# Another ramp for a four-layer graph kernel: first weights, then the first nodes graph by graph, with four warm-up products

## The chip, the cores and the metric

The kernel runs on all 8 cores of one Trainium2 chip. The time is the device time of the slowest core in microseconds (us). A run's profile gives each core's span, from its first to its last instruction, and the clock that TensorE (PE) was granted. The other engines are VectorE (DVE), ScalarE (ACT), GpSimd (POOL) and SyncE (SP), which issues every DMA.

## The reference, cut to what matters

128 graphs of 128 nodes with 256 features go through four graph layers; each layer's output is added to its input and normalised over the features.

```
x = layernorm(x + relu([x, (adj @ x) / degree] @ W0.T))              # layer 0
x = layernorm(x + softmax(q . (adj @ k) / 16) * (x @ Wv))            # layer 1
x = layernorm(x + hypergraph(layernorm(relu(hypergraph(x)))) + x)    # layer 2, incidence = adj != 0
x = layernorm(x + relu(sum_k  T^k x @ Wk + bk))                      # layer 3, three hops
```

What matters here is the first of them: it needs the turned nodes `xT`, the turned adjacency `adjT` and the two halves of `W0` (`wa` for a node itself, `wb` for its neighbours), so these are the first tiles that any product can use. The hypergraph layer needs `incT`, a 0/1 mask made from `adjT`, and its product `mixer`.

## The kernel before, in words

Each core takes 16 graphs as 8 pairs; a pair is the unit of every task, and a task is written `name:pair`. For an accurate product each operand is split into a rounded high part (ACT) and a remainder (POOL or DVE), and three TensorE products are summed (`three`, L804: lines L806, L807, L808). So a product of a pair with a weight (`neighbors`, `self`) is 2 graphs x 2 halves x 3 = 12 TensorE instructions of 256 columns, and it can start only when nodes and weight are loaded, rounded and split.

Nothing decides the order of the work at run time. Each engine has a string with all its tasks in their order (PE_ORDER, DVE_ORDER, ACT_ORDER, POOL_ORDER, SP_ORDER) and carries them out strictly in it; a task waits on semaphores for what it needs, and whatever is queued behind it on that engine waits too. In PE_ORDER the number behind the @ is the PSUM bank. The UNIT_ strings give buffers to tiles.

The tasks at the start, which the change touches, with their lines:

- SP: `load_adjT:0` (L558), `load_xT:0` (L554, both graphs of the pair, 256 KB), `load_wb`, `load_wa` (L610), `load_adj:0`, `load_xT:1`, then vectors, nodes, masks and adjacencies of later pairs.
- POOL: it writes constants, the identity matrix last (L649), and then takes up its tasks: `split_xT` (L681), `split_adjT` (L685), `split_mixer` (L691) and others.
- PE: it waits for the identity matrix (L788), multiplies it WARM_UPS = 8 times by itself into bank 0 (L791; a float32 product is two instructions in the trace), and then starts `mixer:0` (L958), `neighbors:0`, `self:0`, `aggregate:0`, `neighbors:1`.
- ACT: `round_adjT:0` (L1131), `scale_inc:0` (L1213, L1215), `round_first_b:0`, `round_first_a:0` (L1125, one graph of `xT` each), `copy_mixer:0` (L1222, waits for `mixer:0`), `round_mixer:0` (L1172), `round_wb:0`, `round_wa:0` (L1097), `round_xT:1` (L1119), `round_xwb:0` (L1138, waits for `neighbors:0`).
- DVE: `count_edges:0` (L1442), `split_first_b:0`, `split_first_a:0` (L1563), `make_dn:0`, `split_wb:0` (L1320), `sum_degree:0`, `split_wa:0` (L1316), `split_xwb:0` (L1358).

The end is the same in both versions: PE's last tasks are `hop_zero:7` and the two halves of the last pair's hop, and DVE and POOL normalise that pair one graph after the other.

Of the kernel before, what the change touches and what calls it, by code (L numbers as in the profile page):

```python
# [12 lines left out]
P = 128  # L13
PAIR = 2
GROUP = 2

WARM_UPS = 8
# [5 lines left out]
PE_ORDER = """  # L23
    mixer:0@0 neighbors:0@1 self:0@2 aggregate:0@3 neighbors:1@4 neighbors:2@5 neighbors:3@6 aggregate:1@7 aggregate:2@0
    self:1@1 self:2@3 self:3@2 aggregate:3@4 mixer:1@5 mixer:2@6 mixer:3@7 neighbors:4@1 neighbors:5@0 neighbors:6@3
    aggregate:4@5 make_g:0@6 neighbors:7@1 flip_x1:0@7 aggregate:5@0 mixer:4@3 self:4@4 self:5@2 aggregate:6@5 mixer:5@6
    keys:0@1 flip_x1:1@7 make_scores:0@3 weigh:0@4 mixer:6@6 mixer:7@1 keys:1@3 flip_x1:2@7 self:6@4 self:7@6 weigh:1@0
    aggregate:7@2 flip_x1:3@3 keys:2@1 spread:1@5 values:0@7 keys:3@4 gather_w:1@0 weigh:2@2 flip_x1:4@5 values:1@3
    flip_x1:5@1 weigh:3@6 keys:4@0 make_bias:0@7 values:2@4 weigh:4@2 keys:5@5 make_mean:0@3 spread:3@1 weigh:5@0 values:3@7
    mix:0@6 mix:1@2 spread:5@5 values:4@3 gather_w:3@0 hidden_a:0@1 hidden_b:0@6 gather_w:5@5 hidden_b:1@2 flip_x1:6@0  # L30
    hidden_a:1@1 flip_h_b:0@4 flip_h_a:0@5 flip_x1:7@6 values:5@7 keys:6@3 keys:7@0 flip_h_b:1@1 weigh:6@2 flip_h_a:1@6
    mix:2@7 weigh:7@3 project:0@5 hidden_b:2@4 spread:7@0 mix:3@6 hidden_a:2@7 project:1@2 gather_w:7@3 convolve:0@1
    hidden_b:3@5 hidden_a:3@0 flip_h_b:2@6 mix:4@7 mix:5@4 flip_h_a:2@1 values:6@3 flip_h_b:3@2 values:7@0 convolve:1@5
    project:2@6 flip_x3:0@7 flip_h_a:3@3 hidden_a:4@4 hop_two_a:0@1 hidden_a:5@0 mix:6@5 hidden_b:4@2 hidden_b:5@6
    flip_x3:1@7 hidden_b:6@3 flip_h_a:4@4 flip_h_b:4@0 flip_h_b:5@5 hidden_a:6@2 hop_two_a:1@6 mix:7@7 convolve:2@4
    flip_h_a:5@0 hop_two_b:0@2 hidden_a:7@5 hop_two_b:1@3 flip_h_a:6@7 flip_h_b:6@4 hidden_b:7@0 project:3@5
    spread_scores:0@7 flip_h_b:7@4 project:4@0 flip_h_a:7@7 spread_scores:1@1 project:5@2 convolve:3@3 convolve:4@6
    project:6@5 project:7@4 convolve:5@0 gather_one_a:0@1 gather_one_a:1@7 gather_one_b:0@2 gather_one_b:1@3 convolve:6@6
    hop_one:0@5 convolve:7@4 flip_x3:2@0 flip_x3:3@6 flip_x3:4@5 hop_zero:0@1 hop_two_b:2@2 hop_two_a:2@4 hop_one:1@0
    hop_two_b:3@1 gather_zero:0@6 spread_scores:2@5 hop_two_a:3@0 hop_two_a:4@2 hop_two_b:4@4 spread_scores:3@3 hop_zero:1@7  # L40
    spread_scores:4@5 gather_zero:1@6 hop_zero:2@3 gather_one_b:2@0 gather_one_a:2@1 flip_x3:5@2 hop_one:2@4
    gather_one_b:3@5 gather_one_b:4@7 hop_two_a:5@6 hop_two_b:5@3 hop_one:3@2 spread_scores:5@4 gather_one_a:3@0
    gather_one_a:4@1 gather_zero:2@3 hop_one:4@6 hop_one:5@4 gather_one_b:5@2 gather_one_a:5@3 flip_x3:6@6 flip_x3:7@0
    hop_zero:3@5 gather_zero:3@1 hop_two_b:6@7 hop_two_a:6@4 hop_two_a:7@2 gather_zero:4@3 spread_scores:6@6 hop_two_b:7@0
    hop_zero:4@5 hop_zero:5@1 spread_scores:7@6 hop_one:6@4 gather_one_b:6@7 gather_one_a:6@0 gather_zero:5@2 hop_one:7@5
    gather_one_b:7@6 gather_one_a:7@3 hop_zero:6@1 gather_zero:6@4 hop_zero:7@0 zero_a:7@7 zero_b:7@5"""
# [264 lines left out]
def graph_layers(nc, nodes, nodes_t, w0, wqk, wv1, w1, w2, wk, wk_two, wv3, vectors_in, b1, b2, ab, bk, out):  # L311
    PAIRS, _, _ = nodes.shape
    N = P
# [10 lines left out]
    with ctx:  # L324
# [1323 lines left out]
```

## Time and profile before

| what | us |
|---|---|
| time, 3 runs: median (lowest to highest) | 210.47 (210.45 to 210.73) |
| the profiled execution's own time | 210.57 |
| its span on the slowest core (core 7) | 208.8 |
| spans of the 8 cores | 206.5 to 208.8 |
| PE busy on that core | 195.8 (94%) |
| DVE, ACT, POOL busy | 160.4, 146.5, 146.8 |
| chain of waits: share of PE, DVE | 91%, 5% |

The time is that of the whole execution and is 1.8 us longer than the slowest core's span. Times in the rows are counted from a core's own first instruction. PE instructions are pipelined: in a timeline the distance from one start to the next is the pace, and the printed length of one is longer than that.

### The profile page before, as it was taken

To read this page: it belongs to the slowest core of one execution; us is meant where nothing else is said; L and a number is where in the kernel's file an instruction comes from. 1 tells how busy PE (TensorE), PEld (TensorE's weight loads), DVE (VectorE), ACT (ScalarE), POOL (GpSimd) and SP (SyncE) were. 2 spreads that over 40 slices of the span, in tenths; PEclk is the share of its full clock that TensorE was granted. 3 is DMA by queue.
4 is the path that set the end of the run, shared out by engine and by line. 5 is a ranking of instruction groups with operands and counts; after the bars stand their busy time and mean duration, and the time that the engine had idled before them with its cause. 6 is when DMAs were issued, how large, how long until landed. Compare 5 with 4: busy or idle time off the path is not lost.

```text
span 208.8 us, 4768 instructions; the slowest of 8 cores (206.5 to 208.8 us)
## 1 busy us (share of the span) xinstructions
PE 195.8 (94%) x1505; PEld 188.9 (90%) x1505; DVE 160.4 (77%) x527; ACT 146.5 (70%) x322; POOL 146.8 (70%) x259
## 2 busy tenths in 40 slices
PE   4599999999999999999999999999999999999940
PEld 4599999999999988999899889999999999999930
DVE  1527467887558599985899789986599995998994
ACT  5438989999992798755883984385339977757522
POOL 5268999999999989169584930287957494765783
PEclk9999999999999999999999999999999999999995
DMA  4899984768200000000000000001000023011004
GB/s 129 235 284 291 240 212 109 214 138 245 81 25 5 0 2 3 0 0 3 2 2 3 0 0 0 5 0 39 16 0 3 0 82 99 27 55 50 23 27 151
DMA packets 10260, 14.61 MB, mean 70 GB/s; under 512 B 1398, under 2 KB 5884, under 8 KB 10236
## 3 DMA queue, kind: packets, MB, share of 16 engines
q1 hardware_dynamic: 10236, 14.31, 24.2%
q8 instruction: 12, 0.20, 0.4%
q14 instruction: 12, 0.10, 0.2%
HBM read 12.21 MB, written 2.10 MB: 69 GB/s over the span
## 4 chain that ended last, share of the span: by engine, by line
PE 91%; DVE 5%; POOL 1%; issue 1%; ACT 1%; POOLq 0%
PE bank L806 24%; PE bank L808 23%; PE bank L807 23%; PE bank L927 4%; PE bank L968 3%; PE bank L826 3%; PE bank L987 3%; PE bank L958 2%; PE bank L791 2%; PE bank L1037 1%; PE bank L836 1%; DVE y_out L1536 1%; DVE stats L1373 1%; DVE y_out L1546 0%; DVE y_out L1553 0%
## 5 line engine op out<-in xcount | busy, mean ns | idle before, releaser
L806 PE MATMUL bank<-w_hi,units_split 128*128 128x256 f32 (+1 forms) x160 | 51.5, 322 | 2.3 <-DVE w_lo L1320 2.3
L808 PE MATMUL bank<-w_hi,units_split 128*128 128x256 f32 (+1 forms) x160 | 49.8, 311 | 0.0
L807 PE MATMUL bank<-w_lo,units_split 128*128 128x256 f32 (+1 forms) x160 | 49.7, 311 | 0.0
L806 PEld LDWEIGHTS bank<-w_hi,units_split 128*128 128x128 f32 x160 | 31.3, 196 | 3.6 <-DVE w_lo L1320 2.6
L808 PEld LDWEIGHTS bank<-w_hi,units_split 128*128 128x128 f32 x160 | 31.2, 195 | 1.5
L807 PEld LDWEIGHTS bank<-w_lo,units_split 128*128 128x128 f32 x160 | 31.3, 196 | 1.0
L737 POOL TENSOR_TENSOR rstd<-variance_eps,minus_half 128x2 f32<-128x2 f32 x39 | 27.3, 700 | 3.1
L1148 ACT ACTIVATE units_middle<-units_middle,offset,rstd 128x256 f32<-128x256 f32 x48 | 26.0, 594 | 3.2 <-POOL offset L740 3.0
L1358 DVE TENSOR_TENSOR units_split<-bank,units_split 128x512 fp32r<-128x512 f32 x32 | 21.7, 684 | 7.1 <-ACT units_split L1138 6.7
L1373 DVE BATCH_NORM_STATS2 stats<-units_middle 128x6 f32<-128x256 f32 x48 | 17.4, 410 | 2.7 <-POOL units_middle L761 2.7
L806 PE MATMUL bank<-wk_hi,units_split 128*128 128x256 f32 x64 | 18.4, 288 | 0.0
L807 PE MATMUL bank<-wk_lo,units_split 128*128 128x256 f32 x64 | 18.0, 282 | 0.0
L808 PE MATMUL bank<-wk_hi,units_split 128*128 128x256 f32 x64 | 18.0, 281 | 0.0
L1172 ACT ACTIVATE units_split<-units_middle 128x512 fp32r<-128x512 f32 x16 | 10.1, 631 | 7.9 <-DVE units_middle L1485 5.6
L713 POOL TENSOR_TENSOR units_split<-units_middle,units_split 128x512 fp32r<-128x512 f32 x8 | 10.4, 1304 | 7.3 <-ACT units_split L1172 7.2
L691 POOL TENSOR_TENSOR units_split_half<-units_narrow,units_split_half 128x256 fp32r<-128x256 f32 x8 | 5.9, 738 | 13.1 <-ACT units_split_half L1172 13.1
L806 PE MATMUL bank<-units_split,units_split_half 128*128 128x256 f32 x48 | 14.3, 299 | 0.2 <-POOL units_split L713 0.2
L767 POOL TENSOR_TENSOR units_middle<-units_middle,b_all 128x512 f32<-128x512 f32 x8 | 10.2, 1289 | 5.8 <-ACT units_middle L1228 5.8
L735 POOL TENSOR_TENSOR mean_minus<-moments,minus_one 128x2 f32<-128x2 f32 x31 | 6.5, 211 | 10.7 <-DVE moments L1381 10.5
L1138 ACT ACTIVATE units_split<-bank 128x512 fp32r<-128x512 f32 x16 | 9.5, 597 | 6.4 <-PE bank L968 3.8
L808 PE MATMUL bank<-units_split,units_split_half 128*128 128x256 f32 x48 | 13.7, 285 | 0.0
L807 PE MATMUL bank<-units_split,units_split_half 128*128 128x256 f32 x48 | 13.7, 284 | 0.0
(177 smaller groups left out, 668.2 us busy)
## 6 DMA issues: line engine op xcount, KB each, us to landing
xT_in<-in_nodes_t SPq DMA_DIRECT2D x8, 256.0 KB, 7.0
x_in<-in_nodes SPq DMA_DIRECT2D x8, 256.0 KB, 4.1
out<-y_out SPq DMA_DIRECT2D x7, 256.0 KB, 2.0
adjT_in<-in_nodes_t SPq DMA_DIRECT2D x8, 128.0 KB, 6.7
adj_in<-in_nodes_t SPq DMA_DIRECT2D x8, 128.0 KB, 6.7
masks_in<-in_nodes SPq DMA_DIRECT2D x8, 128.0 KB, 5.8
adj_c<-in_nodes_t SPq DMA_DIRECT2D x8, 128.0 KB, 3.5
units_wide<-in_w SPq DMA_DIRECT2D x2, 512.0 KB, 4.4
```

What stands on the lines that cost most here:

```text
L713: pool.tensor_tensor(flat(of(hop_lo, t)), flat(of(hop_whole, t)), flat(of(hop_hi, t)).bitcast(F32), ALU.subtract)\
L737: last = pool.tensor_tensor(rstd[:, norm, t.pair], variance_eps[:, norm, t.pair], minus_half[:], ALU.pow)
L767: pool.tensor_tensor(of(x2_twice, t), of(x2_twice, t), b2_all[:].unsqueeze(1).broadcast_to([P, PAIR, F]), ALU.add)\
L806: pe.matmul(dst, rows[0], columns[0], start=start, stop=False)
L807: pe.matmul(dst, rows[0], columns[1], start=False, stop=False)
L808: return pe.matmul(dst, rows[1], columns[0], start=False, stop=stop)
L927: last = pe.matmul(bank[:, b * N:(b + 1) * N], of(keysT, t)[:, c, b], whole[:, c, b], start=c == 0, stop=c == FC - 1)
L1138: act.activation(as_row(of(dst, t)), bank_of(source, t)[:, 0:width], ACT.Copy)\
L1148: last = act.activation(x, x, ACT.Identity, bias=offset[:, norm, t.pair, b:b + 1], scale=rstd[:, norm, t.pair, b:b + 1])
L1172: act.activation(flat(of(hi, t)), flat(of(full, t)), ACT.Copy).then_inc(S[task], 1)
L1358: dve.tensor_tensor(as_row(of(lo, t)), bank_of(source, t)[:, 0:width], as_row(of(hi, t)).bitcast(F32), ALU.subtract)\
L1373: last = dve.bn_stats(stats[:, norm, t.pair, b], of(NORMED[norm], t)[:, b])
```

## The change

The kernel's arithmetic is unchanged; what changes is the start and the written order of all tasks.

- The first DMAs are `load_wb`, then the first pair's nodes in two DMAs of 128 KB, one per graph (`load_first_a`, `load_first_b`), then `load_adjT:0`, `load_wa`, `load_xT:1`. Each half has its own semaphore, and `round_first_a` and `round_first_b` wait for their own half.
- PE warms up on a tile of zeros (`warm`) that POOL writes first of all, with 4 products and not 8, and waits for the identity matrix only afterwards.
- The orders and the buffers of all engines are written anew. `neighbors:0` now comes ahead of `mixer:0`; `make_bias:0` moves forward to the start; `load_two` moves back behind `load_x:2`.
- `keep_warm` is added, but its list is empty and no order names it.

The core of the diff:

```diff
-WARM_UPS = 8
+WARM_UPS = 4
 PE_ORDER = """
-    mixer:0@0 neighbors:0@1 self:0@2 aggregate:0@3 neighbors:1@4 neighbors:2@5 neighbors:3@6 aggregate:1@7 aggregate:2@0
+    neighbors:0@0 mixer:0@1 aggregate:0@2 self:0@3 make_bias:0@4 neighbors:1@5 self:1@6 neighbors:2@7 neighbors:3@0
...
 DVE_ORDER = """
-    count_edges:0 invert_count:0 split_first_b:0 split_first_a:0 make_dn:0 split_wb:0 sum_degree:0 split_wa:0
-    invert_degree:0 split_xwb:0 count_edges:1 add_x1:0 count_edges:2 count_edges:3 count_edges:4 split_xwb:1 split_xwb:2
+    split_wb:0 split_first_a:0 split_first_b:0 count_edges:0 invert_count:0 split_xwb:0 split_wa:0 make_dn:0 sum_degree:0
+    split_bias:0 count_edges:1 invert_degree:0 invert_count:1 copy_bias:0 count_edges:2 add_x1:0 invert_count:2 split_xwb:1
...
 ACT_ORDER = """
-    round_adjT:0 scale_inc:0 round_first_b:0 round_first_a:0 copy_mixer:0 round_mixer:0 round_wb:0 round_wa:0 round_xT:1
-    round_xwb:0 round_xT:2 round_xT:3 scale_agg:0 round_adjT:1 round_adjT:2 round_xwb:1 round_adjT:3 round_adjT:4
+    round_wb:0 round_first_a:0 round_first_b:0 round_adjT:0 round_xwb:0 scale_inc:0 round_wa:0 copy_mixer:0 round_xT:1
+    round_mixer:0 round_bias:0 round_xT:2 round_adjT:1 scale_agg:0 round_xT:3 round_adjT:2 scale_inc:1 round_xwb:1 relu_x1:0
...
 POOL_ORDER = """
-    split_adjT:0 split_mixer:0 floor_degree:0 split_xT:1 split_xT:2 mask_adj:0 split_xT:3 split_adjT:1 split_adjT:2
+    split_adjT:0 split_xT:1 floor_degree:0 split_xT:2 split_adjT:1 split_xT:3 mask_adj:0 split_mixer:0 split_adjT:2
+    mask_adj:1 floor_degree:1 split_adjT:3 floor_degree:2 split_adjT:4 split_wv:0 sum_x1:0 split_xT:4 split_xT:5 root_x1:0
...
 SP_ORDER = """
-    load_adjT:0 load_xT:0 load_wb:0 load_wa:0 load_adj:0 load_xT:1 load_vectors:0 load_xT:2 load_masks:0 load_xT:3 load_ab:0
+    load_wb:0 load_first_a:0 load_first_b:0 load_adjT:0 load_wa:0 load_xT:1 load_bias:0 load_adj:0 load_xT:2 load_adjT:1
...
+            def load_first(b, task):
+                def go(t):
+                    sp.dma_start(graph_of(xT_in(t), b), graph_of(nodes_t[t.pair][:, XT:XT + FC * PAIR * N], b)).then_inc(LOADED[task], 16)
+                return go
...
         def _(pool):
+            pool.memset(warm[:], 0.0).then_inc(warm_zeroed, 1)
             pool.memset(ident[:, :], 0.0).then_inc(zeroed, 1)
...
+            pe.wait_ge(warm_zeroed, 1)
+            for _ in range(WARM_UPS):
+                pe.matmul(banks[0][:, 0:P], warm[:], warm[:], start=True, stop=True)
             pe.wait_ge(zeroed, 11)
-            for _ in range(WARM_UPS):
-                pe.matmul(banks[0][:, 0:P], ident[:, :], ident[:, :], start=True, stop=True)
...
             def round_first(b, task):
                 def go(t):
-                    landed(act, xT_loaded, t)
+                    act.wait_ge(LOADED[("load_first_a", "load_first_b")[b]], 16)
```

## Rows read from the trace of the kernel before

**Rows 1.** The page, busy time of each engine on core 7
```profile
PE 195.8 (94%) x1505; PEld 188.9 (90%) x1505; DVE 160.4 (77%) x527; ACT 146.5 (70%) x322; POOL 146.8 (70%) x259
```
**Rows 2.** The cores: span and mean granted TensorE clock
```profile
core 0: 207.8 us, clock 0.977
...
core 3: 206.5 us, clock 0.990
...
core 7: 208.8 us, clock 0.987
```
**Rows 3.** Waits of PE, core 7: line, released by, us in total, times, longest
```profile
PE bank L791 <- POOL ident L649: 2.7, 1, 2.7
PE bank L806 <- DVE w_lo L1320: 2.3, 1, 2.3
PE bank L806 <- POOL units_split L713: 0.2, 1, 0.2
```
**Rows 4.** Timeline of the start, core 7: start us, us, engine line operation
```profile
1.16 0.42 SPq L554 DMA_DIRECT2D xT_in<-in_nodes_t  x1
...
2.69 3.79 PE L791 MATMUL bank<-ident 128*128 128x128 f32 x16 [2.69 <-POOL ident L649]
...
4.03 0.68 ACT L1215 ACTIVATE units_inc<-units_narrow,edge_inv 128x128 f32<-128x128 f32 x2
...
4.62 0.71 ACT L1125 ACTIVATE units_split<-xT_in 128x256 fp32r<-128x256 f32 x2
...
5.05 0.76 DVE L1563 TENSOR_TENSOR units_split<-xT_in,units_split 128x256 fp32r<-128x256 f32 x2 [1.16 <-ACT units_split L1125]
...
6.27 1.07 PE L958 MATMUL bank<-units_inc,units_narrow 128*128 128x129 f32 x4
...
7.37 0.39 ACT L1222 ACTIVATE units_narrow<-bank 128x256 f32<-128x256 f32 x1 [2.04 <-PE bank L958]
...
8.11 1.13 ACT L1097 ACTIVATE w_hi<-units_middle 128x512 fp32r<-128x512 f32 x2
...
8.76 0.79 DVE L1320 TENSOR_TENSOR w_lo<-units_middle,w_hi 128x512 fp32r<-128x512 f32 x1 [0.42 <-ACT w_hi L1097]
...
10.63 1.28 POOL L681 TENSOR_TENSOR units_split<-xT_in,units_split 128x512 fp32r<-128x512 f32 x1
...
12.57 0.60 ACT L1138 ACTIVATE units_split<-bank 128x512 fp32r<-128x512 f32 x1 [2.20 <-PE bank L808]
```
**Rows 5.** Timeline of PE, core 7: starts 12 instructions apart, and one between
```profile
9.61 0.58 PE L806 MATMUL bank<-w_hi,units_split 128*128 128x256 f32 x1 [2.27 <-DVE w_lo L1320]
...
12.33 0.41 PE L806 MATMUL bank<-w_hi,units_split 128*128 128x256 f32 x1
...
15.53 0.32 PE L806 MATMUL bank<-units_split,units_split_half 128*128 128x256 f32 x1
...
15.93 0.29 PE L806 MATMUL bank<-w_hi,units_split 128*128 128x256 f32 x1
...
17.37 0.28 PE L806 MATMUL bank<-w_hi,units_split 128*128 128x256 f32 x1
```
**Rows 6.** Windows, core 0: stretch, busy of five engines, PEclk, DMA share, GB/s
```profile
9.60:11.00 1.40, 1.40 (x10) 1.40 (x11) 1.04 (x3) 0.54 (x1) 0.58 (x1) 0.87 0.83 293
...
11.00:14.00 3.00, 3.00 (x16) 3.00 (x16) 1.17 (x5) 1.74 (x4) 2.32 (x2) 0.50 0.92 255
...
14.00:15.00 1.00, 1.00 (x10) 1.00 (x9) 0.00 (x0) 0.01 (x1) 1.00 (x3) 0.98 0.91 279
```
**Rows 7.** The same view, core 3
```profile
11.00:14.00 3.00, 3.00 (x25) 2.82 (x24) 1.19 (x5) 1.91 (x4) 2.38 (x3) 1.00 0.99 310
```
**Rows 8.** DMA issues, cores 0, 6 and 7: first nodes, KB, us to landing
```profile
xT_in<-in_nodes_t SPq DMA_DIRECT2D x1, 256.0 KB, 5.3
...
xT_in<-in_nodes_t SPq DMA_DIRECT2D x1, 256.0 KB, 4.9
...
xT_in<-in_nodes_t SPq DMA_DIRECT2D x1, 256.0 KB, 2.6
```

More of the change, by code:

```diff
@@ L15 @@
 GROUP = 2
-WARM_UPS = 8
+WARM_UPS = 4
+KEEP_WARM = ()
 BANKS = 8
@@ L23 @@
 PE_ORDER = """
-    mixer:0@0 neighbors:0@1 self:0@2 aggregate:0@3 neighbors:1@4 neighbors:2@5 neighbors:3@6 aggregate:1@7 aggregate:2@0
[L25 to L38, printed above, removed]
@@ new lines @@
+    aggregate:1@1 aggregate:2@4 mixer:1@2 mixer:2@3 aggregate:3@5 self:2@7 self:3@0 mixer:3@1 neighbors:4@6 neighbors:5@4
+    make_g:0@2 flip_x1:0@7 neighbors:6@3 neighbors:7@1 values:0@6 keys:0@4 aggregate:4@2 flip_x1:1@7 mixer:4@5 mixer:5@3
+    mixer:6@0 make_scores:0@1 self:4@2 mixer:7@7 keys:1@5 weigh:0@4 weigh:1@1 aggregate:5@3 self:5@0 spread:1@7 flip_x1:2@5
+    self:6@2 aggregate:6@4 self:7@1 keys:2@3 flip_x1:3@0 aggregate:7@7 weigh:2@5 gather_w:1@4 values:1@2 keys:3@3
+    flip_x1:4@7 values:2@0 flip_x1:5@4 weigh:3@5 values:3@6 keys:4@1 keys:5@2 weigh:4@3 spread:3@7 make_mean:0@5 weigh:5@4
@@ L786, in _, with keep_warm @@
         def _(pe):
+            pe.wait_ge(warm_zeroed, 1)
+            for _ in range(WARM_UPS):
+                pe.matmul(banks[0][:, 0:P], warm[:], warm[:], start=True, stop=True)
             pe.wait_ge(zeroed, 11)
-            for _ in range(WARM_UPS):
-                pe.matmul(banks[0][:, 0:P], ident[:, :], ident[:, :], start=True, stop=True)
+            def keep_warm(t):
+                for _ in range(KEEP_WARM[t.pair]):
+                    pe.matmul(bank_of("keep_warm", t)[:, 0:P], warm[:], warm[:], start=True, stop=True)
             def wait_split(name, t):
@@ L797, in take @@
             def take(t, task):
-                if BEFORE[task, t.pair]:
+                if BEFORE[task, t.pair] and BEFORE[task, t.pair][0] != "keep_warm":
                     user, pair = BEFORE[task, t.pair]
@@ L1079, in zero_graph @@
                 return go
-            run(PE_ORDER, dict({"self": self_product}, zero_a=zero_graph(0, "zero_a"), zero_b=zero_graph(1, "zero_b"), make_g=make_g, make_mean=make_mean, make_scores=make_scores,
+            run(PE_ORDER, dict({"keep_warm": keep_warm, "self": self_product}, zero_a=zero_graph(0, "zero_a"), zero_b=zero_graph(1, "zero_b"), make_g=make_g, make_mean=make_mean, make_scores=make_scores,
                 neighbors=neighbors, aggregate=aggregate,
```

215 lines of the change are left out of this document (114 added, 101 removed).

## The prediction, made before the change was run

> **What bounds the kernel now.** I read the page's busy times first, then the waits of PE, then the timeline of the first 18 us, and last the cores and their clocks side by side. PE is busy for 195.8 of 208.8 us [rows 1]. Its waits are three: 2.7 us for the identity matrix before the warm-up, 2.3 us before `neighbors:0`, and 0.2 us at one other place [rows 3]. So from the moment `neighbors:0` starts, at 9.61, until the last product PE works without a gap, and what follows its last product is the same in both versions. The span of a core is therefore: the start of PE's dense work, plus what is lost while its clock is low, plus a constant. Only the first two can be changed at the start of the kernel.
>
> The clock has to be read from the pace. On core 7 twelve products of 256 columns take 12.33 - 9.61 = 2.72 us at first and 17.37 - 15.93 = 1.44 us later [rows 5]: 1.2 GHz against 2.4 GHz. The slow pace lasts until about 15.7 (the product at 15.53 is the one between both), so 6.1 us ran at half speed and 3.1 us were lost. The clock column of core 7 doesn't show it; the pace does. Core 0 had the high clock when its dense work began at 9.6 and lost it: 0.87 over 1.4 us, 0.50 over 3.0 us, 0.98 over 1.0 us [rows 6] make 0.36 + 3.0 + 0.04 = 3.4 us at half speed, 1.7 us lost. Core 3 stayed high, with 25 products in the stretch in which core 0 had 16 [rows 6, 7], and lost nothing. The spans agree with it: 208.8 - 9.6 - 3.1 = 196.1, 207.8 - 9.6 - 1.7 = 196.5 and 206.5 - 9.6 - 0 = 196.9 [rows 2]. The constant is 196.5 within 0.4, and the slowest core is the one with the worst clock.
>
> What sets 9.61? The chain is: warm-ups until 6.48, `mixer:0` behind them until 7.34, `copy_mixer:0` at 7.37, `round_wb` at 8.11 behind it on ACT, `split_wb` at 8.76, done 9.55 [rows 4]. The data was there long before: on core 7 the first nodes landed 2.6 us after their issue at 1.16, so at 3.8; on core 0 after 5.3, at 6.5, and on core 6 after 4.9, at 6.1 [rows 4, 8]. Those 2.7 us between the cores cost nothing today, because the warm-ups cover them.
>
> **The change, part by part.**
>
> The start of `neighbors:0` (call it S). It needs `wb` and graph a, both rounded and split. `wb` is the first DMA, of 256 KB; graph a ends at 384 KB in the queue, exactly where the whole of `xT:0` ended before (128 + 256 KB). I take the old landing for it; the spread over the cores is the bound. From landing to product: `round_first_a` 0.4, `split_first_a` 0.4 [rows 4], 0.15 for the hand-overs, so S is the landing + 0.95. On core 0 that is 7.45, on core 6 7.0. On core 7 `wb` decides: landed by 3.8, when 384 KB were there, and 3.5 by my estimate for 256 KB; round 0.55, `split_wb` 0.8, then 0.4 for `split_first_a` behind it on DVE: S = 5.3. PE then starts 2.1 to 4.3 us earlier than the old 9.6.
>
> The new wait behind it. ACT now has `round_xwb:0` ahead of `scale_inc:0`. `round_xwb:0` waits for `neighbors:0`, and queued behind it are `scale_inc:0`, `round_wa`, `copy_mixer:0` and `round_xT:1`. PE's second task, `mixer:0`, waits for `scale_inc:0`. By the old rows ACT starts `round_xwb:0` 12.57 - 9.61 = 2.96 us after `neighbors:0` at the low clock, is through the queue slot 0.5 later, and `scale_inc:0` takes 0.8 [rows 4]. So `mixer:0` starts at S + 2.96 + 0.5 + 0.8 + 0.05 = S + 4.3, and PE stands still for about 1.6 us ahead of it. From there on I find no further wait: `aggregate:0` needs `split_xwb:0` (DVE, S + 4.2), `self:0` needs `split_wa` (1.3 after `mixer:0`, while `mixer:0` and `aggregate:0` cover it), `neighbors:1` needs `round_xT:1` and its 1.28 us on POOL [rows 4], done about 3.4 us after `mixer:0` starts, and is wanted after 4.7 at the low clock, 2.6 at the high one (a wait of 0.8 on a core with a good clock, which isn't the slowest).
>
> So dense work starts at D = S + 4.3: 9.6 on core 7, 11.3 on core 6, 11.7 on core 0. What is left to do then is less than before: `neighbors:0` is done (1.44 at full clock), `mixer:0` isn't (half of its 1.07, 0.5): 0.95 us less. This is all that the earlier start of PE brings, because the gap hands the rest back.
>
> Change of a core's span = (D - old start) - 0.95 + the change of its clock loss. Core 7: 0.0 - 0.95 = -0.95, so 207.85. Core 0: 2.1 - 0.95 = +1.15, so 208.95 with its old loss of 1.7. Core 6, with D at 11.3, loses up to 0.75 if its dense work began at 9.6 as well.
>
> The clock. Before, PE had 3.8 us of warm-up and 1.07 us of `mixer:0` in one piece, and then 2.3 us of rest. After, it has about 1.9 us of warm-up (half of 3.79), a rest until S, `neighbors:0` for 2.7 us, a rest of 1.6 us, and then dense work. No piece before D is as long as the old one, so I expect no core to enter the dense work with a high clock for sure. The loss on a core then lies between the 1.7 of core 0 and the 3.1 of core 7 [rows 5, 6], nothing tells which, and the slowest of the four late cores (two of them in rows 8) decides. I take 2.3 for it: core 0 comes to 207.8 + 1.15 + 0.6 = 209.55. The bounds are 208.95 and 210.35 for this core.
>
> A rule of the Trainium skill bears on this: "TensorE: Matmul & The Clock Gate", section "What's actually happening", has it that low is the default of the clock and that activity releases it. By that rule halving the warm-up gives up something, and each core would pay the full 3.1; this is the third rival below. The trace agrees only in part: with eight warm-ups core 7 was at the low pace at 9.61 all the same [rows 5], and core 0 lost its high clock after the rest [rows 6].
>
> Four warm-ups less and the earlier warm-up: worth nothing by themselves, as they are over before S, where before they were on the chain until 6.48. The extra DMA (two issues of 0.42 for one, 0.4 us of SP time) is ahead of nothing urgent but `adjT:0` and `wa`, which are wanted at S + 3.5 and later; if `adjT:0` landed late it would cost what it is late, between 0 and 1. Its pieces of 512 bytes have no row; between 0 and 0.5 us on S. Everything after the start is reordered too. PE's work is the same, and the old order shows 0.2 us of waits in 190 us, the new one can't beat that by more than 0.2; upward I allow one `split_xT` (1.28 us) for a task of PE that comes before its operand. I take 0.
>
> **Sum.** Slowest span 209.5 (core 0 or another late one), plus the 1.8 between span and time of the profiled execution (210.57 - 208.8): 211.3. The profiled execution is 0.1 above the median of 210.47, which I neglect.
>
> **Rivals.**
>
> First: the late cores aren't late. If all cores get their first 384 KB as core 7 did, D is 9.6 everywhere, and the slowest core is one with a loss of 3.1: 208.8 - 0.95 = 207.85, a time of 209.6, faster. It decides from a landing of graph a at 4.9: below it D stays under 10.1 and core 7's kind is ahead of the median by more than 0.4. For it: core 7 landed at 3.8. Against it: 6.5 and 6.1 on cores 0 and 6 with the same queue ahead. Chance 0.28. The Trainium skill, "HBM Reference", section "Specifications (TRN2)", says that two cores of a pair that stream together get about the same share each; by that no core would lag and this rival would hold. The landings of rows 8 don't agree with it.
>
> Second: it evens out. The landing is at 5 to 5.5 on the slowest, or clock losses at their lower end: D of 10.6 gives 208.8 + 1.0 - 0.95 = 208.85, a time of 210.6. Chance 0.20.
>
> Third: the full clock loss meets the latest core: 207.8 + 1.15 + 1.4 = 210.35, a time of 212.1. Chance 0.12.
>
> Fourth: the new order has a wait of its own after the start (`make_scores` is now wanted while `load_two` is issued only after `make_g`; or POOL is late with a `split_xT`): 1.3 us on top, 212.6. Chance 0.05. My forecast itself, 210.9 to 211.9: chance 0.35.
>
> **How the numbers follow.** A measurement of this kernel tells a change from none at about 0.2%, 0.4 us. Faster: the first rival, 0.28. Same: the second, 0.20. Slower: forecast and third and fourth, 0.52. The range goes from the first rival, 209.5, to the third with a little room, 212.4. The forecast's own range is 210.9 to 211.9.
>
> **What would show it.** `neighbors:0` at 5 to 7.5 and a first wait of PE until then; a second wait of PE, on ACT's L1215, of about 1.6 us ahead of L958; L958 at about 9.6 on the early cores and beyond 11 on the late ones, with spans in that order; the slow pace still there after 11; no other wait of PE above 0.3 us. The prediction is wrong if the late cores start `mixer:0` before 10.5, if the high clock is held from the start on most cores, or if PE shows a wait of over 1 us after 20.

## The result: slower by 1.15%, more than forecast, and not where it was forecast

| | before | after |
|---|---|---|
| time, median of 4 | 210.60 | 213.37 |
| ratio, 95% interval | | 1.0115 [1.0086, 1.0145] |
| the profiled execution's own time, its span | 210.57, 208.8 | 213.83, 212.0 |
| spans of the 8 cores | 206.5 to 208.8 | 208.5 to 212.0 |

The forecast was 211.3 with a range up to 212.4. (An execution of any of these kernels now and then takes some 20 us more, whatever the code, as one of the four of the kernel after did, 234.26 us; the ratios leave those out, the medians don't, and without it the median after is 212.91.) The kernel before was timed again beside each group of experiments, so times of different groups are compared by their ratios: it took 210.68 beside e1 to e4, 210.84 beside e5 to e8, 210.95 beside e9 to e12, 210.46 beside e13 to e15 and 210.78 beside e16.

The kernel after, the page: busy time on core 7, and the shares of the chain that ended last. They answer to [rows 1].

```profile
PE 196.5 (93%) x1497; PEld 188.0 (89%) x1497; DVE 163.4 (77%) x527; ACT 145.1 (68%) x322; POOL 147.0 (69%) x260
...
PE 81%; DVE 12%; DMA 2%; issue 2%; ACT 2%; POOLq 0%; SPq 0%; POOL 0%; DVEq 0%; ACTq 0%
```

PE does the same work (1497 instructions instead of 1505, four warm-up products of two each fewer). DVE does the same 527 instructions and takes 3.0 us more for them: a first hint. The chain had 91% of PE and 5% of DVE before.

The kernel after, waits of PE on core 7 (released by; us in total, times, longest), beside [rows 3]:

```profile
PE bank L827 <- DVE units_split L1586: 4.0, 1, 4.0
PE bank L979 <- ACT units_inc L1238: 1.4, 1, 1.4
PE bank L805 <- POOL warm L649: 1.0, 1, 1.0
PE bank L827 <- DVE units_split L1381: 0.5, 1, 0.5
PE bank L827 <- POOL units_split L727: 0.2, 1, 0.2
PE bank L1008 <- ACT units_wide L1256: 0.2, 1, 0.2
```

The first two are the start as forecast: PE waits for graph a, and then 1.4 us before `mixer:0`. The third is the wait for the tile of zeros, and the last three are in the body.

The kernel after, timeline of core 7: start us, us, engine, line. Each row answers to one of [rows 4, 5].

```profile
6.03 0.42 ACT L1148 ACTIVATE units_split<-xT_in 128x256 fp32r<-128x256 f32 x1 [2.03 <-DMA xT_in<-in_nodes_t]
...
7.04 0.55 PE L827 MATMUL bank<-w_hi,units_split 128*128 128x256 f32 x1 [3.99 <-DVE units_split L1586]
...
10.79 0.68 ACT L1238 ACTIVATE units_inc<-units_narrow,edge_inv 128x128 f32<-128x128 f32 x2
...
11.53 1.23 PE L979 MATMUL bank<-units_inc,units_narrow 128*128 128x129 f32 x4 [1.36 <-ACT units_inc L1238]
...
16.61 0.38 PE L827 MATMUL bank<-w_hi,units_split 128*128 128x256 f32 x1
...
203.75 0.28 PE L829 MATMUL bank<-units_split,units_split_half 128*128 128x256 f32 x1
```

The kernel before, its last product on the same core:

```profile
200.71 0.28 PE L808 MATMUL bank<-units_split,units_split_half 128*128 128x256 f32 x1
```

Read three distances from it. `neighbors:0` starts at 7.04 and `mixer:0` at 11.53. `neighbors:1`, the first product behind which both versions have the same work left but for one small product, starts at 16.61; before it was 15.93 [rows 5]. So the new start costs this core 0.68 us. From there to the last product it is 203.75 - 16.61 = 187.14; in the kernel before the last product starts at 200.71, 184.78 after `neighbors:1`. The body costs 2.36, and another 0.16 lies behind the last product (8.25 for 8.09). Together 3.2, which is 212.0 - 208.8. Three quarters of the loss are in the part of which the prediction said "I take 0". The body is longer on every core: from `neighbors:1` to the last product it takes 184.78 to 184.86 us on the eight cores before and 186.9 to 187.6 after. This execution was also the slowest of the three comparable ones; in the other two, 212.90 and 212.91 us, the slowest span was 211.1, 2.3 above the 208.8 of the kernel before, and a body's loss of 2.1 to 2.7 accounts for nearly all of that.

Where in the body? The kernel after, the chain of waits near the end (start, us, what):

```profile
164.70 0.44 PE bank L847 x4
180.36 0.89 DVE y_out L1567 x2
181.27 1.75 DVE y_out L1569
```

The kernel before, where DVE takes over the same chain:

```profile
196.67 0.41 DVE stats L1373
```

The kernel after, timeline rows of POOL and DVE at two places, and a third for comparison:

```profile
168.92 1.29 POOL L727 TENSOR_TENSOR units_split<-units_middle,units_split 128x512 fp32r<-128x512 f32 x1 [2.79 <-ACT units_split L1195]
...
168.95 1.80 DVE L1569 SCALAR_TENSOR_TENSOR y_out<-y_out,units_middle 128x512 f32<-128x512 f32 x1
...
181.19 1.28 POOL L727 TENSOR_TENSOR units_split<-units_middle,units_split 128x512 fp32r<-128x512 f32 x1 [1.26 <-ACT units_split L1195]
...
181.27 1.74 DVE L1569 SCALAR_TENSOR_TENSOR y_out<-y_out,units_middle 128x512 f32<-128x512 f32 x1
...
186.03 0.36 PE L827 MATMUL bank<-w_two_hi,units_split 128*128 128x258 f32 x1 [0.53 <-DVE units_split L1381]
...
186.37 1.30 POOL L727 TENSOR_TENSOR units_split<-units_middle,units_split 128x512 fp32r<-128x512 f32 x1
...
186.40 0.68 DVE L1559 TENSOR_TENSOR y_out<-bank,bias_all 128x512 f32<-128x512 f32 x1
...
188.10 0.69 DVE L1569 SCALAR_TENSOR_TENSOR y_out<-y_out,units_middle 128x512 f32<-128x512 f32 x1
```

L1569 is the last step of `sum_out` (relu and add). It takes 0.69 us, but 1.80 and 1.74 where POOL's `lower_hop` (L727) started up to 0.1 us ahead of it. Both times it ends 0.54 us after POOL's instruction does (170.75 and 170.21; 183.01 and 182.47), as if DVE began only when POOL is through. L1559, an addition of the same size, starts 0.03 us behind the same POOL instruction at 186.40 and is not stretched; one of its two inputs is in PSUM. From 180.36 on, the chain is DVE's for the most part (PE has it again from 186.03 to 190.0); before it was DVE's only from 196.67.

The kernel before has such places too, but short ones, as POOL is nearly through when DVE starts (0.98 us in the rows below, and 0.94 at 185.39):

```profile
198.60 1.30 POOL L713 TENSOR_TENSOR units_split<-units_middle,units_split 128x512 fp32r<-128x512 f32 x1 [1.28 <-ACT units_split L1172]
...
199.46 0.98 DVE L1546 SCALAR_TENSOR_TENSOR y_out<-y_out,units_middle 128x512 f32<-128x512 f32 x1
```

So this one line accounts for 1.9 of DVE's 3.0 us (its seven instructions take 7.3 us for 5.4). The Trainium skill, "SBUF — State Buffer", section "Who interferes with whom", states this as a rule: a DVE instruction with both inputs in SBUF and a GpSimd one that reads SBUF exclude each other, and issue order decides who waits. The trace agrees in both places and in the counter-example, and with the other order too: in the kernel before DVE's L1546 starts at 178.43 and takes its 0.69, and POOL's L708, which starts 0.01 us behind it, takes 1.28 us where it takes 0.74 elsewhere. The prediction, which counted PE's work and its operands, had no term for it.

### The profile page after: what moved, and what is told of

It is laid out like the page before. It is cut to its first block, busy times and chain, and to the rows that moved or that the text cites. A ratio compares the mean times of both kernels' runs of the same rounds, so it can differ in the third digit from the quotient of the medians.

```text
span 212.0 us, 4751 instructions; the slowest of 8 cores (208.5 to 212.0 us)
## 1 busy us (share of the span) xinstructions
PE 196.5 (93%) x1497; PEld 188.0 (89%) x1497; DVE 163.4 (77%) x527; ACT 145.1 (68%) x322; POOL 147.0 (69%) x260
## 4 chain that ended last, share of the span: by engine, by line
PE 81%; DVE 12%; DMA 2%; issue 2%; ACT 2%; POOLq 0%; SPq 0%; POOL 0%; DVEq 0%; ACTq 0%
PE bank L827 22%; PE bank L829 20%; PE bank L828 20%; PE bank L989 3%; PE bank L948 3%; PE bank L1008 3%; PE bank L847 3%; DMA xT_in<-in_nodes_t 2%; PE bank L979 2%; DVE y_out L1569 2%; DVE y_out L1567 2%; DVE units_middle L1547 1%; DVE y_out L1559 1%; DVE stats L1396 1%; PE bank L857 1%
## 5 line engine op out<-in xcount | busy, mean ns | idle before, releaser
L827 PE MATMUL bank<-units_split,units_split_half 128*128 128x256 f32 x48 | 14.7, 307 | 0.4 <-POOL units_split L727 0.2
L727 POOL TENSOR_TENSOR units_split<-units_middle,units_split 128x512 fp32r<-128x512 f32 x8 | 10.3, 1293 | 5.4 <-ACT units_split L1195 5.4
L828 PE MATMUL bank<-units_split,units_split_half 128*128 128x256 f32 x48 | 13.8, 287 | 0.0
L829 PE MATMUL bank<-units_split,units_split_half 128*128 128x256 f32 x48 | 13.8, 287 | 0.0
L695 POOL TENSOR_TENSOR units_split<-xT_in,units_split 128x512 fp32r<-128x512 f32 x7 | 9.0, 1289 | 5.1 <-ACT units_split L1140 4.8
L705 POOL TENSOR_TENSOR units_split<-units_middle,units_split 128x512 fp32r<-128x512 f32 x8 | 10.3, 1287 | 3.2 <-ACT units_split L1195 3.2
```

Of the source, the lines that this page charges most:

```text
L695: pool.tensor_tensor(flat3(of(xT_lo, t)), xT_in(t), flat3(of(xT_hi, t)).bitcast(F32), ALU.subtract).then_inc(S["split_xT"], 1)
L705: pool.tensor_tensor(flat(of(lo, t)), flat(of(full, t)), flat(of(hi, t)).bitcast(F32), ALU.subtract).then_inc(S[task], 1)
L727: pool.tensor_tensor(flat(of(hop_lo, t)), flat(of(hop_whole, t)), flat(of(hop_hi, t)).bitcast(F32), ALU.subtract)\
L827: pe.matmul(dst, rows[0], columns[0], start=start, stop=False)
L828: pe.matmul(dst, rows[0], columns[1], start=False, stop=False)
L829: return pe.matmul(dst, rows[1], columns[0], start=False, stop=stop)
```

## The experiments

**Start or body?** Two theories: B, the body's new orders cost it; S, the start does. Two kernels, each with one part alone:

```diff
# e1: WARM_UPS, the loads and the head of each order as before; the rest of all orders and the buffers as after
-    mixer:0@0 neighbors:0@1 self:0@2 aggregate:0@3 neighbors:1@4 ...
+    mixer:0 neighbors:0 self:0 aggregate:0, then PE_ORDER of after
# e2: loads, warm-ups and the head of each order as after; the rest as before
+    neighbors:0 mixer:0 aggregate:0 self:0, then PE_ORDER of before
```

> The start of the kernel before (adjT:0 and xT:0 loaded first, eight warm-ups on the identity matrix, mixer:0 ahead of neighbors:0), and behind aggregate:0 the new orders of all engines. Theory B (body): the new orders behind the start have waits of PE of their own, about 2.3 us in all on core 7 of the changed kernel; then this kernel is about 212.7 us, ratio 1.010, and PE shows small waits near 135, 177 to 187 and 200 us. Theory S (start): the start alone is to blame and the late waits are only its echo; then this kernel is at 210.6, ratio 1.000.

Measured: 213.06, ratio 1.0115 [1.0086, 1.0143]. The body alone gives the whole slowdown, as theory B has it. Its DVE instruction is stretched at the same two places (1.80 and 1.76 us).

> The start of the changed kernel (wb first, the first nodes by graph, four warm-ups on zeros, neighbors:0 ahead of mixer:0), and behind it the old orders. Theory B: only the start's share is left, about 0.7 us on the slowest core: 211.3 us, ratio 1.003. Theory S: 213.3 us, ratio 1.012.

Measured: 212.18, ratio 1.0060 [1.0036, 1.0083]: the start costs something by itself too, 1.3 us, between the 0.7 of theory B and the 2.8 of theory S. Its waits of PE on core 7:

```profile
PE bank L831 <- DVE units_split L1590: 4.6, 2, 2.4
PE bank L983 <- ACT units_inc L1242: 1.4, 1, 1.4
PE bank L809 <- POOL warm L653: 1.0, 1, 1.0
PE bank L831 <- POOL units_split L699: 0.6, 2, 0.4
```

The wait before `mixer:0` is the same 1.4. `split_xT` (L699) is now wanted before POOL has it, as POOL still has the old order there. The two parts sum to 1.75% and the change is 1.15%; with intervals of 0.25 to 0.3 on each the difference is at the edge of what these runs can tell, and part of it are the waits for `split_xT` that only e2 has, 0.6 us on core 7 and 1.2 on core 3. They come after `neighbors:1`: from there to the last product e2 takes 185.4 to 186.5 us on its cores, 0.5 to 1.7 more than before with the same orders, so in e2 the start's cost doesn't end where the three distances above put its end. How start and body add up in the kernel after is not shown closer than this.

**The start's own steps.** e3 is the kernel after with 8 warm-up products; e4 has `scale_inc:0` ahead of `round_xwb:0` on ACT, so that `mixer:0` needn't wait.

```diff
-WARM_UPS = 4
+WARM_UPS = 8
# e4, ACT_ORDER
-    round_wb:0 round_first_a:0 round_first_b:0 round_adjT:0 round_xwb:0 scale_inc:0 ...
+    round_wb:0 round_first_a:0 round_first_b:0 round_adjT:0 scale_inc:0 round_xwb:0 ...
```

> The changed kernel with 8 warm-up products in place of 4. They end at about 5.1 us, before the earliest start of neighbors:0 in the changed kernel (5.4). Theory 'the warm-ups are missed': more cores have the high clock when the dense work starts, the slowest core loses up to 2.6 us less, 211.5 us. Theory 'the data decides': neighbors:0 and mixer:0 start where they did (5.4 to 7.0 and 9.6 to 11.5), the rest of 1.7 us ahead of mixer:0 brings the low clock back on the worst core, and the time is within 0.5 us of 213.4.

> The changed kernel with scale_inc:0 ahead of round_xwb:0 on ACT. The theory of the prediction: mixer:0 no longer waits for neighbors:0 through ACT's queue, starts right behind it (S + 2.7 and not S + 4.3), and the second wait of PE is gone; aggregate:0 may wait 0.3 for split_xwb:0. 1.3 to 1.6 us faster than the changed kernel, so about 211.9 us; by a rival, the 1.28 us splits of POOL are late for the earlier neighbors:1 and take 0.7 of it back, 212.6 us.

Measured: e3 213.29, ratio 1.0126 [1.0081, 1.0171]; e4 213.25 (the median of its three comparable times; 213.75 of all four), ratio 1.0130 [1.0091, 1.0169]. The number of warm-ups is worth nothing that can be measured, as predicted. In e4 the wait of 1.4 us ahead of `mixer:0` went, and `aggregate:0` waited for `split_xwb:0`, which hangs on `neighbors:0` in the same way: 0.6 us on core 0 and 0.4 on core 7. That is less than went, yet neither the expected 211.9 nor the rival's 212.6 came; what took the rest back was not looked for.

**The body: which late task?** The body is read from one distance that doesn't see the start: from the last product that turns a hidden tile (L1008 in the kernel after; the same place of PE's order in all kernels with this body, but not in the kernel before) to the end of the span. The kernel after, that line on core 7, whose last start is the second of the two times, and the span:

```profile
core 7 of [0, 1, 2, 3, 4, 5, 6, 7], span 212.0 us
...
L1008 PE MATMUL bank<-ident,units_wide x64: 270/273/301, 87.9 to 146.2; 128*128 128x128 f32 x64
```

212.0 - 146.2 = 65.8; cores 0 and 3 give 65.5 each, the mean is 65.6. Theory L: POOL and DVE shut each other out, and DVE is the bound of the end. Theory P or W: PE's small waits on late tasks make the time, at 176, 179 and 185 (0.2, 0.3 and 0.7 us over the pace).

```diff
# e7 (e13: pair 1 only, e14: pair 3 only)
             def lower_hop(t):
                 pool.wait_ge(S["round_hop"], t.done())
+                if t.pair in (1, 3):
+                    pool.wait_ge(S["sum_out"], t.pair)
# e8, DVE_ORDER: split_x3T:6 three tasks earlier (the expectations count four)
-    sum_out:2 stats_out:2 invert_rows:4 moments_out:2 sum_one:4 split_x3T:6
+    sum_out:2 stats_out:2 split_x3T:6 invert_rows:4 moments_out:2 sum_one:4
# e9 = e8 and, POOL_ORDER:
-    weigh_edges:5 root_out:2 lower_edges:5
+    weigh_edges:5 lower_edges:5 root_out:2
# e15 = e9 + e7, e16 = e9 + e13
```

> The kernel after, in which POOL starts lower_hop:1 only after sum_out:0 and lower_hop:3 only after sum_out:2. In the kernel after POOL's instruction started up to 0.1 us ahead of DVE's and the DVE instruction took 1.80 and 1.74 us where it takes 0.69 elsewhere. Theory L (the two engines exclude each other there, and DVE is the bound of the last 30 us): both fall to 0.7, DVE's chain at the end is 1.0 to 2.1 us shorter, PE's wait at 186 shrinks by half or more, the time 211.3 to 212.5. Rival P (the body is slow through PE's small waits in all places, and POOL's later start is handed on to the hop products): 213.0 to 213.7.

> The kernel after, with split_x3T:6 four tasks earlier on DVE (ahead of invert_rows:4, moments_out:2, sum_one:4). PE's longest wait of the body, 0.69 us at 186 on this split, goes. Rival P (PE's waits make the time): 212.6 to 213.0. Theory L (DVE is the bound from 180 to the end, an order within it changes nothing): 213.2 to 213.7.

> The kernel after, with split_x3T:6 four tasks earlier on DVE and lower_edges:5 ahead of root_out:2 on POOL. With the split alone moved, PE's wait at 185 did not go, it became a wait of 0.9 us for lower_edges:5, which stood behind root_out:2, which waited for DVE's moments. Theory W (PE's waits in the body, each on another task of DVE or POOL that comes late, are the lost time): the wait falls under 0.4 us and the time is 212.3 to 213.2. Rival D (from 180 on DVE's own work sets the end): PE's wait goes and the time stays, 213.2 to 214.1.

> The kernel after, in which POOL starts lower_hop:1 only after sum_out:0 (the first of the two places where POOL and DVE shut each other out). DVE had idle time of 0.4 us and more between that place and 180, so both theories expect little: from the last turn of a hidden tile to the end of the span 65.6 to 65.8 us, as in the kernel after, on every core.

> The kernel after, in which POOL starts lower_hop:3 only after sum_out:2 (the second place, at 181). Theory L (this collision is what makes the end late): the whole gain of the run with both places, 0.6 to 0.7 us of the time from the last turned hidden tile to the end, is in this one: 65.0 to 65.2 us. Rival (it takes both): 65.4 to 65.8.

> The kernel after with split_x3T:6 earlier on DVE, lower_edges:5 ahead of root_out:2 on POOL, and POOL yielding at both places. Each of the two repairs brought 0.6 us by itself. Theory W (separate small waits, which add up): together 1.0 to 1.3 us, 64.5 to 64.8 us from the last turned hidden tile to the end. Rival (one chain, repaired twice): 0.6 to 0.8 us, 64.9 to 65.2; or POOL's later lower_hop:3 becomes PE's wait again and takes it back, 65.2 or more.

> The kernel after with POOL yielding at the first place alone (lower_hop:1 after sum_out:0), split_x3T:6 earlier on DVE and lower_edges:5 ahead of root_out:2 on POOL. The first alone made the time from the last turned hidden tile to the end 0.8 us shorter (64.8 for 65.6), the two moves together 0.6 (65.0). Theory W (separate waits that add up where no repair makes another task late): 64.1 to 64.4 us. Rival (one chain behind all of them): 64.6 to 65.0.

| kernel | ratio to before, 95% interval | us from L1008's last to the end (mean of cores 0, 3, 7) |
|---|---|---|
| after | 1.0115 [1.0086, 1.0145] | 65.6 |
| e1 (old start) | 1.0115 [1.0086, 1.0143] | 65.4 |
| e8: split earlier | 1.0158 [1.0141, 1.0174] | 66.0 |
| e9: split and edges earlier | 1.0119 [1.0066, 1.0172] | 65.0 |
| e7: POOL yields at 1 and 3 | 1.0099 [1.0071, 1.0126] | 64.9 |
| e14: at 3 only | 1.0182 [1.0099, 1.0265] | 65.6 |
| e13: at 1 only | 1.0129 [1.0059, 1.0199] | 64.7 |
| e15: e9 and e7 | 1.0161 [1.0111, 1.0212] | 64.9 |
| e16: e9 and e13 | 1.0063 [1.0037, 1.0090] | 64.3 |

The distance is good to some 0.2 us between cores; the times of a few runs are not, since the start varies from run to run (below). By their times e7 (212.88) fell between its two theories, e8 (214.06) above both of its, e9 (213.80) into the range of D, and only e16, 211.79 us, is below the kernel after by about the width of its interval (1.1 us by the ratios). So the verdicts here go by the distance. It was chosen when the times of e7 to e9 were known, and only e13 to e16 were forecast by it. Without the last 8 us behind PE's last product, which vary by 0.3, it is sharper and says the same: from the last group of L1008 to the last product 57.8 us in the kernel after and 57.8 in e1, 58.2 in e8, 57.3 in e9, 57.1 in e7, 57.9 in e14, 57.0 in e13, 57.1 in e15 and 56.5 in e16, the three cores within 0.1 of each other.

What follows, one by one. e8 made it worse: PE's wait for the split became one of 0.9 us for `lower_edges:5` (L723), which stood on POOL behind `root_out:2`, which waited for DVE's moments. The profile names no releaser for that wait, but POOL's instruction ends 0.1 us before PE starts:

```profile
184.67 0.72 POOL L723 TENSOR_TENSOR units_split_half<-units_narrow,units_split_half 128x256 fp32r<-128x256 f32 x1
...
185.50 0.36 PE L828 MATMUL bank<-xw_parts,units_split_half 128*128 128x258 f32 x1 [0.91 <-issue]
```

Moving both (e9) took 0.6 us out, which is theory W and against D. In e7, e13 and e14 the stretched instruction is the size it should be where POOL yields. The line of `sum_out`'s last step on core 7 (min/median/max ns) in e7, where the longest is 0.97:

```profile
L1571 DVE SCALAR_TENSOR_TENSOR y_out<-y_out,units_middle x7: 691/692/974, 167.5 to 200.4; 128x512 f32<-128x512 f32 x7
```

In e13, timeline of core 7: the first collision is gone, the second is there.

```profile
168.00 0.69 DVE L1571 SCALAR_TENSOR_TENSOR y_out<-y_out,units_middle 128x512 f32<-128x512 f32 x1
...
168.84 1.30 POOL L729 TENSOR_TENSOR units_split<-units_middle,units_split 128x512 fp32r<-128x512 f32 x1 [3.66 <-DVE y_out L1571]
...
179.47 1.29 POOL L729 TENSOR_TENSOR units_split<-units_middle,units_split 128x512 fp32r<-128x512 f32 x1 [1.23 <-ACT units_split L1197]
...
179.60 1.71 DVE L1571 SCALAR_TENSOR_TENSOR y_out<-y_out,units_middle 128x512 f32<-128x512 f32 x1
```

This was the surprise: both theories expected nothing of the first place, since DVE idles 0.4 us between the two. But the whole gain is there, 0.9 of the 65.6: `sum_out:1` starts 4.6 us after `sum_out:0` and not 5.5, and PE's two waits at 176 and 179, 0.5 us together, are gone from the trace. At the second place (e14) DVE wins 1.05 us and nothing comes of it; theory L had expected 65.0 to 65.2 there. In e14, PE's waits from 100 us on, on core 0, say why: `lower_hop:3` is later by POOL's yielding, and PE waits 0.6 us for it, where it waited 0.5 us for the split.

```profile
PE bank L829 <- POOL units_split L729: 0.8, 2, 0.6
PE bank L1010 <- ACT units_wide L1258: 0.2, 1, 0.2
```

So e14 shows that avoiding the second collision in this way gains nothing, and not that the collision itself costs nothing. The same wait of 0.6 us is in e15 (64.9, not the 64.5 to 64.8 of theory W but in the range of its rival). e16 leaves it out, and the two repairs add up: 0.9 + 0.6 of 65.6 would be 64.1, measured 64.3, in the range that theory W had given. Its waits of PE from 100 us on, core 4:

```profile
PE bank L831 <- POOL units_split L731: 0.2, 1, 0.2
PE bank L1012 <- ACT units_wide L1260: 0.2, 1, 0.2
```

So three edits to the order took back 1.3 of the body's 2.4 us: this part of the lost time is several separate waits of PE, two of them started by a collision of POOL and DVE. The other 1.1 us were not taken apart. The trace of the kernel after has PE late by 0.34 us at 134 (on `relu_hidden`, L1256) and by 0.24 to 0.3 at 50 to 54; they would be part of it, which is argued and not shown.

**Can the start be had cheaper?** e5 gives the kernel before the early zero tile for its 8 warm-ups, nothing else. e6 also rounds and splits `wb` earlier. e10 and e11 are e5 and e6 with 6 more warm-up products between `mixer:0` and `neighbors:0`, where PE rested; e12 is the kernel after with 11 warm-up products and 4 more ahead of `mixer:0`.

```diff
+            pe.wait_ge(warm_zeroed, 1)
             for _ in range(WARM_UPS):
-                pe.matmul(banks[0][:, 0:P], ident[:, :], ident[:, :], start=True, stop=True)
+                pe.matmul(banks[0][:, 0:P], warm[:], warm[:], start=True, stop=True)
+            pe.wait_ge(zeroed, 11)
# e10, e11: ahead of neighbors:0's waits (e12: 4, ahead of mixer:0's)
+                if t.pair == 0:
+                    for _ in range(6):
+                        pe.matmul(bank[:, 0:P], warm[:], warm[:], start=True, stop=True)
```

> The kernel before, with one edit taken from the change: all 8 warm-up products run on the zero tile that POOL writes first, so they end at about 5.1 us and not at 6.5. Theory S (the old start is a chain that begins at the end of the warm-ups): mixer:0 and all behind it comes 1.2 to 1.3 us earlier, neighbors:0 at 8.2 to 8.5, the time 209.2 to 209.8 against 210.5. Rival (loads or the clock are the bound there, as in the kernel after): a core whose weights land late or whose clock falls earlier gives the gain back, 210.2 to 210.8.

> As the run with the early warm-ups, and besides ACT rounds wb ahead of copy_mixer:0 and DVE splits wb ahead of make_dn:0, so neighbors:0 waits for its loads alone, while mixer:0 stays PE's first product. Theory S: PE goes from mixer:0 into neighbors:0 with a gap of under 1.5 us, neighbors:0 at 7.0 to 8.2, the time 208.6 to 209.6. Rival: wb, the third DMA here, lands at 5.3 to 7.9 and the copy of mixer is late for aggregate:0, no gain over the run with the early warm-ups: 209.3 to 210.2.

> The kernel before with the 8 early warm-up products on the zero tile, and 6 more of them between mixer:0 and neighbors:0, where PE rested for 2.3 to 4 us. The products are 1.4 us of work at the high clock and 2.8 us at the low one. Theory C (the clock is lost in the dense work because PE rested ahead of it): most cores enter neighbors:0 with the high clock and keep it, the loss of 1.7 to 3.1 us falls to under 1 us, the time 207.8 to 209.2 against 210.4 with the early warm-ups alone. Rival (the clock follows something else, or the six products delay neighbors:0 where the clock is low): 209.9 to 211.0.

> As the run before it, with ACT's and DVE's order in which wb is rounded and split ahead of copy_mixer:0 and make_dn:0. Theory C: as there and neighbors:0 up to 1 us earlier where the loads allow it, 207.3 to 208.8. Rival: 209.5 to 210.8.

> The kernel after with 11 warm-up products instead of 4, so that PE is busy until neighbors:0 can start, and 4 more between neighbors:0 and mixer:0, where it waited 1.4 us. Nothing else is changed. Theory C: the low stretch after neighbors:0 goes on most cores, 1.7 to 2.6 us of it on the slowest, and the time is 210.8 to 212.0, the body's 2.3 us remain. Rival (the clock isn't held by it): 213.0 to 214.0.

| kernel | time | ratio to before, 95% interval |
|---|---|---|
| e5 | 210.39 | 0.9976 [0.9962, 0.9990] |
| e6 | 210.43 | 0.9964 [0.9930, 0.9997] |
| e10 | 210.07 | 0.9952 [0.9926, 0.9979] |
| e11 | 210.24 | 0.9962 [0.9931, 0.9992] |
| e12 | 214.13 | 1.0112 [1.0056, 1.0168] |

All four built on the kernel before beat both kernels, by 0.5 to 1.0 us against before, and all gained less than their first theory expected: e5, e10 and e11 came into the ranges of their rivals, e6 above both of its ranges, and e12 just above its rival's. They can't be told from each other. In e10 the clock did what theory C says, though the time didn't. From 9.6 to 14.0 us, busy time of the five engines (with counts), PEclk, DMA share and GB/s; first the kernel before, cores 0 and 7, then e10, the same cores:

```profile
9.60:14.00 4.40, 4.40 (x24) 4.40 (x25) 2.21 (x8) 2.28 (x4) 2.90 (x3) 0.62 0.89 267
...
9.60:14.00 4.40, 4.39 (x20) 4.40 (x21) 1.84 (x5) 2.06 (x4) 2.10 (x3) 1.00 1.03 312
```
```profile
9.60:14.00 4.40, 4.40 (x37) 4.22 (x37) 1.61 (x8) 2.87 (x7) 3.77 (x5) 1.00 0.91 227
...
9.60:14.00 4.40, 4.40 (x37) 4.22 (x36) 1.59 (x7) 2.82 (x7) 3.70 (x5) 1.00 0.90 244
```

PE is busy throughout in all four, and the count of its products tells the pace: 20 at the low level (core 7, whose clock column doesn't show it, as the prediction found), 24 with a part of the stretch at the high one, 37 at the high one. Before, seven cores had 20 to 27; in e10 seven had 34 to 37 and one 29, which was at the high pace too but had waits in between. In e11, with the same six products, cores 0, 4 and 7 still had a part of the stretch at the low level (clock 0.74, 0.51 and 0.62). The Trainium skill, "TensorE: Matmul & The Clock Gate", section "What's actually happening", says that activity releases the high clock; the filled rest of e10 agrees with it. The spans of e10 fell to 205.6 to 207.7. The time fell by less: in this execution it is 2.6 us longer than the slowest span, and 2.4 and 2.5 in two of the eight other comparable ones, where in the kernel before it is always 1.7 to 1.9; why was not looked into. And the faster PE runs into what the slow one had covered. Its waits on core 4 of e10, the slowest, and then on core 3 of e12:

```profile
PE bank L963 <- ACT units_inc L1220: 1.1, 1, 1.1
...
PE bank L838 <- DMA units_wide<-in_wqk: 0.9, 1, 0.9
```
```profile
PE bank L827 <- POOL units_split L695: 1.6, 2, 0.9
...
PE bank L827 <- DVE units_split L1589: 0.6, 1, 0.6
PE bank L827 <- DVE units_split L1384: 0.5, 1, 0.5
```

`scale_inc`, a load of weights, the split of `xT` on POOL, the splits on DVE: on e10's slowest core the first two cost 2.0 us. e12 held the high pace from `mixer:0` on on all eight cores as well, and the waits shown, 2.7 us on its slowest core, are as long as what the clock brought; that they took it back is read from the trace and was not tested. The expected 210.8 to 212.0 did not come.

## Why the prediction was wrong, by its own steps

**What held.** The span as start of the dense work plus clock loss plus a constant. The first wait and the second one behind it: 1.4 us ahead of `mixer:0`, on ACT's `scale_inc:0`, forecast 1.6. D = S + 4.3: 11.53 - 7.04 = 4.5 on core 7 (graph b came late there), 4.3 to 5.0 on the others. The latest start, 11.53, forecast 11.7. The loss by the clock on the slowest core: the slow pace lasts from 11.53 to 16.8, a loss of half of that, 2.6 us, forecast 2.3 between 1.7 and 3.1. On cores 3, 4 and 5 the dense work was at the high pace from its start, below the forecast's lower bound, which costs the sum nothing, as they aren't the slowest. The warm-ups at nothing (e3). Taken together the new start cost 0.68 us on the slowest core, 208.8 + 0.68 = 209.5, the span that was forecast; but e2 puts the start alone at 1.3 us.

**What was right only in the sum.** The landing of the first nodes. Core 7, called early, had S at 7.04 instead of 5.3; core 0, called late, at 5.96 instead of 7.45. That the late cores of one execution would be the late ones of the next had no ground: the same first load of 256 KB landed 2.6 us after its issue on core 7 of the kernel before, and 6.1 us after it in e1, which begins with the same loads; the slowest core was 7, 4 and 5 in the three comparable executions of the kernel after. So the agreement of 11.53 with 11.7 is luck as far as the core goes: the spread was forecast, and another core drew its late end. The first rival is answered by that: the spread is there (graph a is rounded at 5.44 on core 6 and at 6.03 on core 7, each as soon as it lands), only not by core. By the Trainium skill, "HBM Reference", section "Specifications (TRN2)", two cores that stream together get about the same share each. The first load of the kernel before, landed after 5.3 us on core 0 and after 2.7 on core 1, doesn't agree with it.

**The step that failed.** "Everything after the start is reordered too … upward I allow one `split_xT` (1.28 us) … I take 0." It cost 2.4 us on core 7 and 2.1 to 2.7 on the eight cores, and e1 shows that the body does it without the new start. The term was named and put at nothing without a reason. The old order had 0.2 us of waits in 190 us; that says a new order can win no more than 0.2, and nothing about how much it can lose, and the text drew only the first half of the conclusion. The fourth rival, with a chance of 0.05 and one late task of 1.3 us, comes nearest, but the time didn't go in one wait: "a PE wait of over 1 us after 20" never came, and "no other wait of PE above 0.3 us" missed by one of 0.5 (0.7 over the pace) at 186; the rest went in pieces of 0.2 to 0.35. The range ended at 212.4, below even the fourth rival's own 212.6, and 211.3 plus the body's 2.4 would have been 213.7.

**What no step had.** Collisions between DVE and POOL. A new order changes which instructions of the two start side by side, and the durations of the old trace were taken as fixed: DVE's total rose by 3.0 us with the same instructions, 1.1 us each at 169 and 181. Of these the one at 169 cost the kernel 0.9 us (e13).

## What to carry to other kernels

When all orders are written anew for the sake of a few microseconds at the start, the body can be the larger bet: where the bottleneck has almost no waits, a new order can win next to nothing there (here 0.2 us) and can lose much more (here 2.4), so try the new start with the old body first, as e2 does. Read a body's loss from a distance inside the trace, between two marks that both versions have, and not from times: here it was good to 0.2 us while the times of one kernel moved by 1 to 2. Removing one wait shows the next task behind it (e8, e14), and a wait repaired by holding another engine back is paid by whoever needs that engine.

## What the runs showed of the hardware that was not expected

A DVE instruction with both inputs in SBUF took 1.80 us instead of 0.69 when a POOL instruction of 1.29 us had started 0.03 us before it, on all eight cores alike; one with an input in PSUM took its usual 0.68 in the same position on core 7. Avoiding the stretched instruction at 169 won 0.9 us (e13); avoiding the one at 181, which is on the chain itself, won nothing, as POOL's instruction then came late for PE (e14).

With six products on zeros in PE's rest of 2 to 4 us the dense work ran at the high pace on all eight cores of e10 and on five of e11, for one before. The kernel gained only 0.7 to 1.0 us with it, of which the early warm-ups alone (e5) bring 0.5, and the intervals of the two overlap; on e10's slowest core waits for `scale_inc` and for a load of weights, 2.0 us together, stood in the way.
